# Local attention: new orders, lags and banks for the stages of six transformer layers

**Trace summary.** The page is one execution under the profiler, slowest core; times in us unless marked ns, Lnnn a source line. Parts: engine busy times, 40 slices in busy tenths (PEclk is TensorE's granted clock), DMA queues, the critical chain, the costliest instruction groups (busy, mean ns, idle before and its releaser), DMA issues.

```text
span 4997.2 us, 163485 instructions
## 1 busy us (share of the span) xinstructions
PE 4547.9 (91%) x53444; PEld 3079.1 (62%) x53444; DVE 4018.9 (80%) x13189; ACT 3199.4 (64%) x6681; POOL 3701.4 (74%) x2666
## 2 busy tenths in 40 slices
PE   7989998949999999999999999999999999999997
PEld 5767775725666666665666666666666666666665
DVE  6822223658999899999999998999989999899996
ACT  2334444626777777777777677777777777777775
POOL 4610001358889899898898888988889988898895
PEclk9989999979999999999999999999999999999999
DMA  1010000012122222112221112211122112211122
GB/s 43 0 35 0 0 0 12 1 44 47 45 48 50 57 53 50 47 45 53 58 52 45 45 45 66 50 47 45 45 70 48 45 45 51 66 46 45 45 52 52
DMA packets 172000, 211.33 MB, mean 42 GB/s; under 512 B 82480, under 2 KB 98232, under 8 KB 170776
## 3 DMA queue, kind: packets, MB, share of 16 engines
q1 hardware_dynamic: 171928, 210.41, 17.1%
HBM read 129.73 MB, written 3.67 MB: 27 GB/s over the span
## 4 chain that ended last, share of the span: by engine, by line
PE 55%; issue 9%; DVE 6%; POOL 4%; ACT 2%; DMA 1%; ACTq 0%; DVEq 0%; POOLq 0%; SPq 0%
PE bank L2012 11%; PE bank L2088 7%; PE bank L2018 7%; PE bank L2056 6%; PE bank L2071 5%; PE bank L2137 5%; DVE logits L1920 5%; PE bank L2034 4%; PE bank L2099 4%; PE bank L2147 3%; ACT weights_T L1803 2%; POOL inv_norm L1678 1%; POOL qk_roped L1668 1%; PE bank L2123 1%; PE bank L2004 1%
## 5 line engine op out<-in xcount | busy, mean ns | idle before, releaser
L1678 POOL TENSOR_TENSOR inv_norm<-sumsq_clamped,neg_half 128x32 f32<-128x32 f32 x192 | 1052.9, 5484 | 16.0
L1668 POOL TENSOR_TENSOR qk_roped<-qk_roped,rope_sin_part 128x1024 f32<-128x1024 f32 x384 | 904.4, 2378 | 17.1 <-DVE rope_sin_part L1878 17.1
L2012 PE MATMUL bank<-wqk,x_shift_T 128*128 128x512 f32 x1536 | 818.5, 636 | 5.8 <-DVE rope_sin_part L1878 3.8
L1920 DVE TENSOR_TENSOR logits<-logits,row_max 128x384 f32<-128x384 f32 x768 | 709.1, 962 | 0.0
L1697 POOL TENSOR_TENSOR attn_out_T<-attn_out_T,inv_denoms 128x512 f32<-128x512 f32 x384 | 547.5, 1447 | 110.8 <-DMA inv_denoms<-row_scratch 108.4
L1876 DVE TENSOR_TENSOR qk_roped<-bank,rope_tab 128x512 f32<-128x512 f32 x768 | 523.5, 682 | 19.0 <-ACT squares L1759 13.2
L1759 ACT ACTIVATE squares<-bank 128x512 f32<-128x512 f32 x768 | 458.9, 598 | 63.3 <-PE bank L2012 60.7
L2071 PE MATMUL bank<-identity,logits 64*128 64x64 f32 x6144 | 277.2, 229 | 241.0 <-DVE logits L1920 209.4
L1790 ACT ACTIVATE attn_out_T<-bank 128x512 f32<-128x512 f32 x384 | 229.3, 597 | 415.4 <-PE bank L2088 415.4
L2071 PEld LDWEIGHTS bank<-identity,logits 64*128 64x128 f32 x6144 | 233.8, 140 | 423.2 <-issue 421.8
L1890 DVE TENSOR_TENSOR qk_roped<-qk_roped,inv_norm 128x1024 f32<-128x1024 f32 x384 | 455.9, 1228 | 25.2 <-POOL inv_norm L1678 23.4
(11 more groups left out here) (242 smaller groups left out, 10278.4 us busy)
## 6 DMA issues: line engine op xcount, KB each, us to landing
inv_denoms<-row_scratch SPq DMA_DIRECT2D x384, 256.0 KB, 4.1
v_first_half<-v SPq DMA_DIRECT2D x192, 256.0 KB, 3.7
v_first_half<-v SPq DMA_DIRECT2D x191, 128.0 KB, 3.6
wqk<-in_L_ffn_Wqkv SPq DMA_DIRECT2D x6, 1024.0 KB
wv<-in_L_ffn_Wqkv SPq DMA_DIRECT2D x6, 512.0 KB
wo<-in_L_ffn_Wo SPq DMA_DIRECT2D x6, 512.0 KB
denoms_packed<-denoms_rows SPq DMA_DIRECT2D x192, 8.0 KB
row_scratch<-inv_denoms_packed SPq DMA_DIRECT2D x192, 8.0 KB, 1.4
```

The source lines that it names most:

```text
L1668: pool.tensor_tensor(t1[:, par, part], t1[:, par, part], t2[:, part], ALU.add).then_inc(u_made, 1)
L1678: pool.tensor_tensor(rn[:, par, :], ssc[:, par, :], neg_half[:, :], ALU.pow).then_inc(rn_made, 1)
L1920: dve.tensor_tensor(part, part, mx[:, par, 4 * g:4 * g + 4].unsqueeze(2).to_broadcast([P, 4, SW]), ALU.subtract).then_inc(logits_made, 1)
L2012: pe.matmul(BANK[f"qk{j}"][:, :], xsT[:, par, :], wqk[:, j * 512:(j + 1) * 512], start=True, stop=True).then_inc(qk_done, 1)
```

**Old kernel.**

| What | us |
|---|---|
| Time before, median of 3 (4922.66 to 4946.6) | 4936.16 |
| Profiled execution, its own time | 4999.0 |
| Its span | 4997.2 |
| TensorE matmuls busy | 4547.9 (91%) |
| VectorE busy | 4018.9 (80%) |
| GpSimd busy | 3701.4 (74%) |
| ScalarE busy | 3199.4 (64%) |

**Computes.**

```python
def attn_layer(x, Wqkv, qs, ksc, Wo):
    b, n, _ = x.shape
    qkv = x @ Wqkv
    q, k, v = jnp.split(qkv, 3, -1)
    sh = lambda t: t.reshape(b, n, HEADS, DIM_HEAD).transpose(0, 2, 1, 3)
    q, k, v = (sh(q), sh(k), sh(v))
    q = l2norm(q) * qs
    k = l2norm(k) * ksc
    freqs, scale = rotary_tables(n)
    cos, sin = (jnp.cos(freqs), jnp.sin(freqs))
    q = q * cos * scale + rotate_half(q) * sin * scale
    inv = 1.0 / scale
    k = k * cos * inv + rotate_half(k) * sin * inv
    out = local_attention(q, k, v)
    out = out.transpose(0, 2, 1, 3).reshape(b, n, INNER)
    return out @ Wo

def ffn_layer(x, g, bln, W1, b1, W2, b2):
    mu = x.mean(-1, keepdims=True)
    var = ((x - mu) ** 2).mean(-1, keepdims=True)
    xn = (x - mu) / jnp.sqrt(var + 1e-05) * g + bln
    hg = xn @ W1 + b1
    a, gate = jnp.split(hg, 2, -1)
    return a * jax.nn.gelu(gate, approximate=False) @ W2 + b2
...
for i in range(DEPTH):
    x = attn_layer(shift_tokens(x), Wqkv[i], q_scale[i], k_scale[i], Wo[i]) + x
    x = ffn_layer(shift_tokens(x), ln_g[i], ln_b[i], W1[i], b1[i], W2[i], b2[i]) + x
```

**Patch.** All stages compute what they did. New are the order of the stages in the list of every engine, their lags (the largest grows from 5 to 7 tiles), the bank of each use, and the number of pairs in which the pipeline fills and drains (3 becomes 4). The reloads of the layers' weights move with the stages. Of the table of banks only the first entries are shown.

```diff
--- before.py
+++ after.py
@@ -1437,34 +1437,34 @@
         EMPTIED[f"turn_logits{j}"] = [(pt_made, 4, j + 1)]
 
     USES = [
-        ("values1", 0, 2),
-        ("turn_qk2", 4, 2),
...
+        ("attend0", 2, 4),
+        ("turn_logits0", 1, 3),
...
     BANK = {use: bank[b] for use, b, _ in USES}
     S_GROUPS = [(0, 2, 4, 6), (1, 3, 5, 7), (8, 10, 12, 14), (9, 11, 13, 15)]
     NT = LAYERS * TILES
-    DEPTH = 3
+    DEPTH = 4
 
 
 
@@ -1592,29 +1592,29 @@
                 load_it(l)
 
             def step(n, p, i=None, l=None):
+                if i == 4:
+                    reload(y_done, 1, load_wo, l)
+                on(row_dens, n, p, 4)
+                on(spread_dens, n, p, 4)
+                if i == 6:
+                    reload(y2_done, 1, load_w2, l)
                 if i == 0:
                     reload(qk_done, 4, load_wqk, l)
-                on(row_dens, n, p, 3)
                 if i == 1:
                     reload(v_done, 2, load_wv, l)
-                on(spread_dens, n, p, 3)
-                if i == 3:
-                    reload(ff_done, 1, load_w1, l)
+                on(pack_dens, n, p, 3)
                 on(first_window, n, p, 2)
                 if i == 4:
-                    reload(y2_done, 1, load_w2, l)
-                if i == 2:
-                    reload(y_done, 1, load_wo, l)
-                on(pack_dens, n, p, 2)
+                    reload(ff_done, 1, load_w1, l)
 
             for n in range(PAIRS):
                 for p in range(2):
                     step(n, p)
             with sp.Fori(1, LAYERS) as l:
-                for k in range(3):
+                for k in range(4):
                     step(PAIRS * l + k, 0, 2 * k, l)
                     step(PAIRS * l + k, 1, 2 * k + 1, l)
-                with sp.Fori(3, PAIRS) as k:
+                with sp.Fori(4, PAIRS) as k:
                     step(PAIRS * l + k, 0)
                     step(PAIRS * l + k, 1)
             for n in range(NB, NB + DEPTH):
@@ -1715,15 +1715,15 @@
 
             def step(n, p):
                 on(fetch, n, p, 0)
-                on(pick_mask, n, p, 1)
+                on(pick_mask, n, p, 2)
+                on(norms, n, p, 2)
+                on(k_prev, n, p, 2)
+                on(ln_rstd, n, p, 5)
+                on(normalise, n, p, 4, 0)
+                on(add_b2, n, p, 6)
+                on(normalise, n, p, 4, 1)
                 on(rope_sum, n, p, 1, 0)
                 on(rope_sum, n, p, 1, 1)
-                on(normalise, n, p, 3, 0)
-                on(normalise, n, p, 3, 1)
-                on(k_prev, n, p, 1)
-                on(norms, n, p, 1)
-                on(ln_rstd, n, p, 3)
-                on(add_b2, n, p, 3)
 
             in_steps(pool, step)
 
@@ -1826,27 +1826,27 @@
                                    bias=b1_col[0:w, bass.ds(n // PAIRS, 1), 1, ch]).then_inc(gelu_made, 1)
 
             def step(n, p):
+                on(square, n, p, 1, 0)
+                on(exps, n, p, 3, 0)
+                on(exps, n, p, 3, 1)
+                on(square, n, p, 1, 1)
+                on(evac_o, n, p, 4, 0)
+                on(ffn_in, n, p, 5)
+                on(evac_o, n, p, 4, 1)
+                on(exps, n, p, 3, 2)
+                on(exps, n, p, 3, 3)
+                on(square, n, p, 1, 2)
+                on(evac_v, n, p, 2, 0)
+                on(evac_v, n, p, 2, 1)
                 on(square, n, p, 1, 3)
                 on(evac_q, n, p, 2, 0)
+                on(evac_z, n, p, 5)
                 on(evac_q, n, p, 2, 1)
-                on(evac_z, n, p, 4)
+                on(evac_dens, n, p, 3)
                 on(evac_k, n, p, 2, 0)
                 on(evac_k, n, p, 2, 1)
-                on(evac_v, n, p, 2, 1)
                 on(attn_in, n, p, 0)
-                on(evac_o, n, p, 3, 1)
-                on(gelu, n, p, 4)
-                on(exps, n, p, 2, 0)
-                on(square, n, p, 0, 0)
-                on(exps, n, p, 2, 1)
-                on(exps, n, p, 2, 2)
-                on(exps, n, p, 2, 3)
-                on(square, n, p, 0, 1)
-                on(ffn_in, n, p, 3)
-                on(evac_dens, n, p, 2)
-                on(evac_o, n, p, 2, 0)
-                on(evac_v, n, p, 1, 0)
-                on(square, n, p, 0, 2)
+                on(gelu, n, p, 5)
 
             in_steps(act, step)
 
@@ -1964,27 +1964,27 @@
                                   ALU.add).then_inc(xa_written, 1)
 
             def step(n, p):
-                on(inv_den, n, p, 3)
-                on(ln_apply, n, p, 4)
-                on(rope, n, p, 1, 2)
-                on(rope, n, p, 1, 3)
-                on(sumsq, n, p, 1)
-                on(masked, n, p, 2, 0)
-                on(masked, n, p, 2, 1)
                 on(take_max, n, p, 2, 0)
                 on(take_max, n, p, 2, 1)
-                on(masked, n, p, 2, 2)
-                on(masked, n, p, 2, 3)
+                on(gate, n, p, 5)
+                on(inv_den, n, p, 3)
+                on(residual, n, p, 4)
                 on(take_max, n, p, 2, 2)
                 on(take_max, n, p, 2, 3)
-                on(ffn_out, n, p, 5)
-                on(residual, n, p, 3)
-                on(gate, n, p, 4)
                 on(rope, n, p, 0, 0)
                 on(rope, n, p, 0, 1)
-                on(ln_stats, n, p, 3)
+                on(ln_stats, n, p, 4)
                 on(q_norm, n, p, 1)
+                on(ffn_out, n, p, 6)
                 on(k_norm, n, p, 1)
+                on(ln_apply, n, p, 4)
+                on(rope, n, p, 0, 2)
+                on(rope, n, p, 0, 3)
+                on(sumsq, n, p, 0)
+                on(masked, n, p, 1, 0)
+                on(masked, n, p, 1, 1)
+                on(masked, n, p, 1, 2)
+                on(masked, n, p, 1, 3)
 
             in_steps(dve, step)
             dve.wait_ge(xa_written, TILES + 2 * NB)
@@ -2148,28 +2148,28 @@
                 e.then_inc(y2_done, 1)
 
             def step(n, p):
+                on(attend, n, p, 4, n, p, 0)
+                on(turn_logits, n, p, 3, n, p, 0)
+                on(qk, n, p, 1, n, p, 1)
+                on(qk, n, p, 1, n, p, 2)
+                on(turn_xm, n, p, 5, n, p)
+                on(attend, n, p, 4, n, p, 1)
+                on(ffn_down, n, p, 7, n, p)
+                on(turn_logits, n, p, 3, n, p, 1)
+                on(turn_back, n, p, 5, n, p)
+                on(qk, n, p, 1, n, p, 3)
+                on(values, n, p, 2, n, p, 0)
                 on(values, n, p, 2, n, p, 1)
-                on(turn_z, n, p, 4, n, p)
+                on(turn_qk, n, p, 2, n, p, 0)
+                on(turn_z, n, p, 5, n, p)
+                on(dens, n, p, 3, n, p)
                 on(turn_qk, n, p, 2, n, p, 2)
+                on(ffn_up, n, p, 5, n, p)
                 on(turn_x, n, p, 0, n, p)
-                on(ffn_up, n, p, 4, n, p)
                 on(scores, n, p, 2, n, p, 0)
-                on(attend, n, p, 3, n, p, 1)
-                on(ffn_down, n, p, 5, n, p)
                 on(scores, n, p, 2, n, p, 1)
                 on(qk, n, p, 0, n, p, 0)
-                on(turn_logits, n, p, 2, n, p, 0)
-                on(project, n, p, 3, n, p)
-                on(turn_logits, n, p, 2, n, p, 1)
-                on(qk, n, p, 0, n, p, 1)
-                on(turn_xm, n, p, 3, n, p)
-                on(values, n, p, 1, n, p, 0)
-                on(dens, n, p, 2, n, p)
-                on(turn_back, n, p, 3, n, p)
-                on(attend, n, p, 2, n, p, 0)
-                on(qk, n, p, 0, n, p, 2)
-                on(qk, n, p, 0, n, p, 3)
-                on(turn_qk, n, p, 1, n, p, 0)
+                on(project, n, p, 4, n, p)
 
             in_steps(pe, step)
 
```

More of the change, by code:

```diff
@@ L1439, in local_transformer @@
     USES = [
-        ("values1", 0, 2),
-        ("turn_qk2", 4, 2),
[L1442 to L1463, removed]
+        ("attend0", 2, 4),
+        ("turn_logits0", 1, 3),
+        ("turn_logits1", 0, 3),
+        ("qk1", 5, 1),
+        ("qk2", 3, 1),
+        ("attend1", 1, 4),
+        ("ffn_down", 1, 7),
+        ("turn_logits2", 0, 3),
+        ("turn_logits3", 4, 3),
+        ("qk3", 2, 1),
+        ("values0", 1, 2),
+        ("values1", 4, 2),
+        ("turn_qk0", 5, 2),
+        ("turn_qk1", 0, 2),
+        ("dens", 4, 3),
+        ("turn_qk2", 5, 2),
+        ("turn_qk3", 3, 2),
+        ("turn_x", 1, 0),
+        ("scores0", 3, 2),
+        ("scores1", 0, 2),
+        ("scores2", 5, 2),
+        ("scores3", 1, 2),
+        ("qk0", 4, 0),
+        ("project", 3, 4)]
     BANK = {use: bank[b] for use, b, _ in USES}
```

**Effect.** Run time went up by 7.0%.

The changed kernel takes 5,295.03 us (median of 4, 5281.15 to 5300.93) against 4,941.38 us before: a ratio of 1.0698, 95% interval 1.0663 to 1.0733. It is 354 us slower, where the prediction had 211 us less than the 4,936 us it started from. The profiled execution of before was 58 us longer than its median, so the two traces differ by only 297.5 us.

The account below looks back on a forecast made before the run. TensorE was taken to pace the local transformer from about 1,200 us on. From 4,936 us, 230 us saved (1.2 us a tile) less about 20 us for deeper lags gave 4,725 us, range 4,640 to 4,880 us.

Parts of the forecast that it names:

- The collision: First max subtractions on VectorE beside GpSimd's softmax scaling take 2.99 us, not 1.05; TensorE's logits transposes wait 1.57 us a tile.
- at worst new gaps take most of it: TensorE's tile: at best 1.45 us a tile falls away, 280 us over 192 tiles; at worst new gaps take most.
- TensorE's idle share (7.25%): Local transformer from about 1,200 us: gaps, about 275 of 3,800 us, that better timing could give back.
- The gain of 230 us: Expected saving over 192 tiles from keeping the products apart: 1.2 us a tile.
- The added cost of deeper lags: Pipeline ends: deepest lag grows from 5 to 7 tiles, costing about 20 us, one tile's time.
- The room seen in the busy times: VectorE and GpSimd, busy 768.42 and 744.51 of 836 us, leave room for a tile of TensorE's length.
- The way to slower that was named: Norm products meet GpSimd's scaling or rope sums: 2.6 us hold-up a tile for 1.94, about 5,050 us; slower's chance 0.09.

**Why the prediction was wrong.**

**The main cause: three uses in a row in one PSUM bank.** The change put `ffn_down` (the second feed-forward product) into bank 1 straight behind `attend1` (the second half of the attention output) and ahead of `values0` (the first half of v). TensorE waited 248 us for ScalarE to empty the bank of `attend1` and 193 us for VectorE to empty it of `ffn_down` (the stage `ffn_out`), 441 us where the waits on the logits that the change removed had been 204 us. With four of the 24 bank numbers changed, and every order and lag left as in the change, the kernel took 4,887 us in place of 5,295, and 1.5% less than the kernel before on the same chip. With the number of `ffn_down` alone changed it took 5,011 us. The Trainium skill, "PSUM — Partial Sum Buffer", section "PSUM bank collisions raise a hardware error", asks for semaphores by bank (or by bank and quarter of the partitions) and not by address. The kernel's waits ahead of these uses go by bank; no run here leaves one out, so none shows what that would do.

**The collision was read rightly.** The prediction said that products with two SBUF operands on VectorE and GpSimd hold each other up, and that GpSimd's power does not. With the products apart in time the subtraction of the row maximum fell from 962 to 557 ns and the softmax scaling from 1,447 to 1,277 ns. The Trainium skill, "SBUF — State Buffer", section "Who interferes with whom", states such a conflict between a VectorE instruction with two SBUF inputs and a GpSimd instruction that reads SBUF; the trace agrees for the products, with these numbers. The same section of the Trainium skill calls the shared ports an exclusive lock. The trace shows no such hold-up by the power, though it reads SBUF too: in the kernel before, two subtractions beside a power of 5.46 us took 1.05 us, and another two, while GpSimd was idle, 1.02 us.

**The step that failed** is "at worst new gaps take most of it": new gaps were to cost at most the 280 us that could be won. It took TensorE's idle share (7.25%) as all that there was to win or lose, as if a new order could only fill gaps. The new gaps cost 441 us of waits, more than twice the 204 us that were removed, and the idle time of TensorE from 1,200 us on grew from 296 to 528 us. They could be read in the change: its table of banks has `attend1` and `ffn_down` next to each other with the same number (lines that the diff leaves out), and VectorE's list has `ffn_out` behind two stages that wait for others. The gain of 230 us that was expected was also more than the 204 us of waits that the collision had cost. The prediction looked at which products overlap and not at who must empty the bank that comes next. The added cost of deeper lags, put at 20 us, was not measured by itself; the kernel with four banks changed has the same lags and is 77 us faster than before.

**The room seen in the busy times was no room in the chain.** The prediction took it from VectorE's and GpSimd's busy times that a tile of TensorE's length had room for them, and they did have time left. But the step is also held by a chain over three engines: from the transpose ahead of the layer norm over VectorE's statistics, GpSimd's power and VectorE's `ln_apply` back to TensorE it takes 4.41 us, and TensorE's list has 0.86 us less work meanwhile (both in one tile, with the bank of `ffn_down` alone changed). This stayed hidden behind the waits on bank 1. In the kernel with four banks changed it costs 177 us; with TensorE's part of it moved later 175 us came up at the next bank that VectorE's rope empties, and the time stayed at 4,883 us. With the four banks changed 77 us were won, not the forecast 211. This chain is the largest of the 299 us of waits that TensorE still has there; that loosening it would bring the rest was not shown.

**The way to slower that was named did not occur.** The prediction feared that the norm products would meet GpSimd's scaling or rope sums and bring the time to 5,050 us, with 2.6 us of hold-up a tile, a figure that comes from no row. They take 1,226 ns as against 1,228 before.

**A part of the loss is the clock.** From 1,200 us on TensorE idled 296 us before (3,797 less 3,501) and 528 us after (4,094.7 less 3,566.4), 232 us more; its busy time grew by the other 65 us of the traces' difference, for the same matmuls. In the changed kernel TensorE waits some 1.83 us ahead of `ffn_down` in 94 steps (of one tile each) and mostly 0.8 us in 95 others. Behind the longer wait the next two matmuls for q and k took over 1.5 us in at least 54 of the 94 steps; behind the shorter one they took 1.02 us wherever the trace has both. Two tiles took 42.56 us where the matmuls kept their speed and 43.0 to 44.7 us where they did not. Summed over the trace that is some 60 us (an estimate from these times). Stretches of the changed kernel and of the one with four banks changed (columns: PE, PEld, DVE, ACT, POOL busy, then granted clock, DMA share, GB/s); the changed kernel first:

```profile
3700.00:3720.00 20.00, 17.53 (x172) 9.87 (x162) 13.52 (x52) 10.73 (x23) 15.00 (x11) 0.83 0.15 36
```

```profile
3700.00:3720.00 20.00, 18.87 (x255) 12.64 (x254) 17.65 (x63) 14.18 (x32) 19.41 (x13) 1.00 0.21 47
```

In the first stretch the clock fell to 0.83. From the changed kernel's trace to that of the one with four banks changed the span shrank by 415 us: 204 us are idle time of TensorE and 211 us busy time. So the 441 us of waits are the main part of what the bank numbers cost, but not an exact account of it.

**What to carry to other kernels.**

In a software pipeline, check a new order bank by bank: for each use of a PSUM bank, who empties it, what stands ahead of that stage in the emptying engine's list, and when the next use starts. Idle time of today is no bound on what a new order can lose. When one wait is taken away, look for the chain that it covered: here each remedy uncovered the next one, and busy times showed none of them.

**What the runs showed that was not expected.**

The same gap was followed by slow matmuls in one kernel and hardly ever in another. In the changed kernel a gap of 1.83 us ahead of `ffn_down` was followed by slow matmuls and by a second gap:

```profile
3709.95 0.91 PE L2147 MATMUL bank<-w,hidden_T 128*128 128x128 f32 x6 [1.83 <-ACT attn_out_T L1790]
3710.79 0.89 PE L2071 MATMUL bank<-identity,logits 64*128 64x64 f32 x16
3711.61 0.47 PE L2123 MATMUL bank<-identity,x_mid_shift_T 128*128 128x128 f32 x1
3711.88 1.92 PE L2012 MATMUL bank<-wqk,x_shift_T 128*128 128x512 f32 x2
3714.24 3.78 PE L2018 MATMUL bank<-wv,x_shift_T 128*128 128x512 f32 x4 [0.45 <-DVE layer_x L1963]
```

The two matmuls of `qk3` took 1.92 us and the four of `values` 3.78, where another tile of the same trace has 1.02 and 1.98: the lower of the clock's two levels, 1.2 in place of 2.4 GHz. With `ffn_out` moved ahead on VectorE, and nothing else changed in the changed kernel, the gap of 1.83 us was still there (93 times), but slow matmuls for q and k followed it only 3 times, not 54; the granted clock from 1,200 us on was 1.00 there, as against 0.97 in the changed kernel. The fall comes ahead of the second gap, so that gap is not its cause. What differs before it is that the changed kernel also waits 1.2 us for `values0` in the tile before, and the other one 0.7 us for the transpose behind the layer norm; which of the differences holds the clock was not tested.

The clock is also part of how the time could fall by 219 us with this move, though only 193 us of waits were taken away and 138 us of others came up. Two tiles without slow matmuls take 42.56 us in the changed kernel and 40.94 us there, which over 94 pairs makes 152 us; the slow matmuls had cost some 60 us more (both estimates).

TensorE's busy time is not its need: it was 4,547.9 us before and 4,400.9 us with four banks changed, for the same 53,444 matmuls. How much of the 147 us is clock and how much matmuls drawn out by waits was not separated; the granted clock from 1,200 us on was 0.99 before and 1.00 with four banks changed, so the clock can be only a part.
